# Projecting the values of all batches and heads ahead of the attention units, 256 columns at a time

**Trace summary.** One profiled execution on the slowest core, in us unless ns is written; L12 is line 12 of the kernel. 1 busy time (PEld: TensorE's weight loads), 2 busy tenths in 40 slices (PEclk: granted clock), 3 DMA queues, 4 the chain that ended last, 5 costly groups with the idle time before them and its releaser, 6 DMA issues. The chain is left out here.

```text
span 1395.0 us, 23805 instructions
## 1 busy us (share of the span) xinstructions
PE 1165.9 (84%) x6194; PEld 530.8 (38%) x6195; DVE 922.0 (66%) x1743; ACT 672.8 (48%) x1291; POOL 420.4 (30%) x391
## 2 busy tenths in 40 slices
PE   5599989989999998999899899999798839998000
PEld 3023323333332332333233233332496528887000
DVE  4588777877877777687687678783276654444344
ACT  1046656665665666566566567677332202222012
POOL 4313314133141331413224042100121435551775
PEclk9579999999999999999999999999898959999555
DMA  2532240331404124033240403504450015554344
GB/s 93 107 46 49 39 94 17 58 86 23 70 21 84 44 41 93 12 63 78 28 74 14 91 29 46 104 2 138 136 152 31 1 36 146 152 151 118 93 137 134
DMA packets 67754, 102.12 MB, mean 73 GB/s; under 512 B 10592, under 2 KB 57312, under 8 KB 64608
## 3 DMA queue, kind: packets, MB, share of 16 engines
q1 hardware_dynamic: 60768, 82.48, 25.9%
q0 software_dynamic: 6912, 18.88, 5.2%
HBM read 69.61 MB, written 31.46 MB: 72 GB/s over the span
## 5 line engine op out<-in xcount | busy, mean ns | idle before, releaser
L466 DVE TENSOR_REDUCE halfmax<-rowmax_ps 128x1 f32<-128x512 f32 x1024 | 635.3, 682 | 208.5 <-PE rowmax_ps L288 207.9
L431 ACT ACTIVATE probs<-scores_ps 128x512 f32<-128x512 f32 x1024 | 531.4, 608 | 347.5 <-PE scores_ps L299 326.6
L288 PE MATMUL rowmax_ps<-k_st,q_st 96*128 96x512 bf16 x1024 | 403.2, 395 | 33.6 <-DMA q_st<-parts_dram 17.5
L299 PE MATMUL scores_ps<-q_st,k_st 98*128 98x512 bf16 x1024 | 390.8, 385 | 29.8 <-ACT probs L431 19.2
L311 PE MATMUL acc_ps<-probs,v_sb 128*32 128x512 f32 x2048 | 278.0, 615 | 0.1
L299 PEld LDWEIGHTS scores_ps<-q_st,k_st 98*128 98x128 bf16 x1024 | 100.0, 98 | 293.8 <-ACT probs L431 171.8
L288 PEld LDWEIGHTS rowmax_ps<-k_st,q_st 96*128 96x128 bf16 x1024 | 100.7, 98 | 170.3 <-DVE halfmax L466 77.2
L550 POOL TENSOR_TENSOR term_c<-raw,cos_sb 128x512 f32<-128x512 f32 x31 | 39.4, 1269 | 308.2 <-DVE swapped L460 308.2
L1080 POOL DMA_INDIRECT rows<-rows_dram,fetch_ids x80 | 75.8, 948 | 74.2 <-PE rows_t_ps L1105 40.6
L1116 PE MATMUL gate_up_ps<-weights,rows_t 128*128 x320 | 79.1, 391 | 4.5 <-issue 4.5
L255 PE MATMUL misc_ps<-xt_sb,w_sb 128*128 128x512 f32 x128 | 72.4, 693 | 11.2 <-DMA xt_sb<-in_x_t 7.3
(11 more groups left out here) (145 smaller groups left out, 1017.7 us busy)
## 6 DMA issues: line engine op xcount, KB each, us to landing
parts_dram<-part SPq DMA_DIRECT2D x192, 64.0 KB
k_st<-parts_dram SPq DMA_DIRECT2D x96, 128.0 KB, 4.6
q_st<-parts_dram SPq DMA_DIRECT2D x96, 128.0 KB, 7.6
out_dram<-result SPq DMA_DIRECT2D x40, 256.0 KB, 2.2
xt_sb<-in_x_t SPq DMA_DIRECT2D x9, 1024.0 KB, 6.4
weights<-in_gate_up SPq DMA_DIRECT2D x2, 2048.0 KB, 10.1
x_q<-in_x SPq DMA_DIRECT2D x8, 512.0 KB, 5.0
rows_dram<-x SPq DMA_DIRECT2D x8, 512.0 KB, 3.1
```

Of the source, the lines that this page charges most:

```text
L288: nc.tensor.matmul(rowmax_ps[r % BANKS][:, :], q_st[par][0:ROWS, qt // 4, g, qt % 4 * P:(qt % 4 + 1) * P], k_st[par][0:ROWS, g, kh * HALF: ...
L299: nc.tensor.matmul(scores_ps[i % BANKS][:, :], k_st[par][:, g, s % KT * P:(s % KT + 1) * P], q_st[par][:, s // KT, g, :], start=True, stop ...
L431: nc.scalar.activation(probs[vs % 2][:, g, :], scores_ps[(vs * HG + g) % BANKS][:, :], ACT.Exp, scale=SCALE).then_inc(probs_ready, EXP_COUNT)
L466: nc.vector.tensor_reduce(halfmax[:, qt % 4, g, kh:kh + 1], rowmax_ps[r % BANKS][:, :], AX.X, ALU.max, negate=True).then_inc(rowmax_read, 1)
```

**Starting point.**

| what | before |
|---|---|
| time, median of 3 runs | 1399.5 us (1396.39 to 1404.37) |
| profiled execution: time, span | 1396.91 us, 1395.0 us |
| busy share of the span: PE, DVE, ACT, POOL | 84%, 66%, 48%, 30% |
| PE busy and granted clock, 35 to 70 us | 19.52 of 35.00 us, 0.52 |
| the same, 70 to 105 us | 34.26 of 35.00 us, 0.80 |
| the same, 560 to 840 us | 265.11 of 280.00 us, 0.98 |
| DVE and ACT busy, 560 to 840 us | 210.69 us, 173.19 us |

**Computes.**

```python
# x: (4, 1024, 256), w_qkv: (256, 768), 16 heads of 16
qkv = (x @ w_qkv).reshape(B, L, 3, H, HD)
q, k, v = qkv[:, :, 0], qkv[:, :, 1], qkv[:, :, 2]
q = rope(transpose(q)); k = rope(transpose(k)); v = transpose(v)
att = softmax(einsum('bhqd,bhkd->bhqk', q, k) * scale)
out = einsum('bhqk,bhkd->bhqd', att, v)
return transpose(out).reshape(B, L, D) @ w_proj
...
x = layernorm(x + attention(x)); x = layernorm(x + experts(x))
```

**Patch.** The value columns of the weights get a buffer of their own (`wv_sb`). `project_v` no longer belongs to a unit: it makes a chunk of two row tiles for all 16 heads, with four matmuls of 256 columns into a `scores_ps` bank, and there are 16 chunks for the four batches. Three come ahead of the opening pass, one within its projections, and twelve after its first twelve steps. ACT copies each chunk into `attn`, the buffer of the attention output, where a unit's slice stands until POOL has placed it in `v_sb`. The x of batches 1 to 3 is loaded early, into the buffers of the probabilities (`early_x`). The value projections inside the 14 units that had one are gone, and `v_raw` with them.

```diff
-        w_sb = sb("w_sb", [P, 2, 3 * HG * HD])
+        w_sb = sb("w_sb", [P, 2, 2 * HG * HD])
+        wv_sb = sb("wv_sb", [P, 2, D])
-        v_raw = sb("v_raw", [P, KT, HG, HD])
+        early_x = [probs[p][:, :, :].rearrange("p g n -> p (g n)").rearrange("p (c t) -> p c t", c=2) for p in range(2)]
+        v_of = attn[:, :].rearrange("p (b u t c) -> p b u t c", b=B, u=GROUPS, t=KT)
...
@@ sync: unit @@
-                    sp.wait_ge(v_ready, u + 3)
+                    sp.wait_ge(qk_ready, u * 2 + 6)
                     load_w(u + 3)
                     if par:
+                        if not this:
+                            sp.wait_ge(v_ready, CHUNKS)
                         load_x((u + 3) // GROUPS % B)
+                        if not this:
+                            sp.wait_ge(v_ready, 2 * CHUNKS)
+                            load_early_x(3)
@@ sync: start @@
             sp.dma_start(sin_sb[:, :], sin_t).then_inc(consts, 16)
-            sp.wait_ge(v_ready, 1)
+            for c in range(2):
+                load_wv(c)
+            load_early_x(1)
+            load_early_x(2)
+            sp.wait_ge(qk_ready, 2)
             load_w(1)
@@ tensor @@
-            def project_v(v):
-
-                for t in range(KT):
+            def project_v(i):
+
+                batch, t2 = i // CHUNKS, i % CHUNKS * 2
+                if i % CHUNKS == 0:
+                    if batch == 0:
+                        pe.wait_ge(wv_loaded, 2 * 16)
+                    else:
+                        pe.wait_ge(early_loaded[(batch - 1) % 2], (batch + 1) // 2 * 16)
+                source = xt_sb[:, :, :] if batch == 0 else early_x[(batch - 1) % 2]
+                if i >= BANKS:
+                    pe.wait_ge(v_copied, i - (BANKS - 1))
+                for t in range(2):
                     for c in range(2):
-                        last = nc.tensor.matmul(misc_ps[:, t * HG * HD:(t + 1) * HG * HD], xt_sb[:, c, t * P:(t + 1) * P],
-                                                w_sb[:, c, 2 * HG * HD:3 * HG * HD], start=(c == 0), stop=(c == 1))
+                        last = nc.tensor.matmul(scores_ps[i % BANKS][:, t * D:(t + 1) * D], source[:, c, (t2 + t) * P:(t2 + t + 1) * P],
+                                                wv_sb[:, c, :], start=(c == 0), stop=(c == 1))
                 last.then_inc(v_ready, 1)
...
+                if first and i == 0:
+                    pe.wait_ge(v_copied, B * CHUNKS)
...
-                    pe.wait_ge(v_copied, 1)
+                    pe.wait_ge(raw_copied, 2)
                     project_qk(1, 0, 0)
+                    project_v(3)
                     pe.wait_ge(raw_copied, 3)
                     project_qk(1, 0, 1)
-                    pe.wait_ge(raw_copied, 4)
-                    project_v(1)
...
                         if more:
                             rowmax_scores(w, wpar, ws, g, first=opening)
+                    if opening and s - CUT < (B - 1) * CHUNKS:
+                        project_v(CHUNKS + s - CUT)
...
-                    if s == CUT + 6 and this and after:
-                        pe.wait_ge(raw_copied, u * 2 + 6)
-                        project_v(u + 2)
...
-            pe.wait_ge(raw_copied, 2)
-            project_v(0)
+            for i in range(BANKS):
+                project_v(i)
             units(pe, unit)
@@ scalar @@
-            def copy_v(v, first=False):
-                act.wait_ge(v_ready, v + 1)
-                if not first:
-                    act.wait_ge(v_placed, v)
-                nc.scalar.copy(v_raw[:, :, :, :].rearrange("p t g d -> p (t g d)"), misc_ps[:, :]).then_inc(v_copied, 1)
+            def copy_v(i):
+                act.wait_ge(v_ready, i + 1)
+                batch, t2 = i // CHUNKS, i % CHUNKS * 2
+                nc.scalar.copy(v_of[:, batch, :, t2:t2 + 2, :].rearrange("p u t c -> p t u c"),
+                               scores_ps[i % BANKS][:, :].rearrange("p (t u c) -> p t u c", t=2, u=GROUPS)).then_inc(v_copied, 1)
...
@@ gpsimd: place_v @@
-                wait_apart(pool, (v_cleared, 4), (v_copied, v + 1), *([] if first else [(pv_done, (v - 1) * STEPS)]))
-                nc.gpsimd.tensor_copy(v_sb[par][:, :, :, 0:HD], v_raw[:, :, :, :]).then_inc(v_placed, 1)
+                pool.wait_ge(v_copied, CHUNKS if first else B * CHUNKS)
+                if not first:
+                    pool.wait_ge(pv_done, (v - 1) * STEPS)
+                nc.gpsimd.tensor_copy(v_sb[par][:, :, :, 0:HD], attn[:, bass.ds(v * (KT * HG * HD), KT * HG * HD)]
+                                      .rearrange("p (t g d) -> p t g d", g=HG, d=HD)).then_inc(v_placed, 1)
```

More of the change, by code:

```diff
@@ L19 @@
 BANKS = 3
+CHUNKS = KT // 2
 EXP_COUNT = 2
@@ L113, in attention @@
         w_loaded = sem("w_loaded")
+        wv_loaded = sem("wv_loaded")
         x_loaded = sem("x_loaded")
+        early_loaded = [sem(f"early_loaded{p}") for p in range(2)]
         qk_ready = sem("qk_ready")
@@ L178, in load_w, with load_wv, load_early_x @@
             def load_w(v):
-                sp.dma_start(w_sb[:, :, :], w_units[v % GROUPS].rearrange("(c p) n -> p c n", p=P)).then_inc(w_loaded, 16)
+                sp.dma_start(w_sb[:, :, :], w_units[v % GROUPS, :, 0:2 * HG * HD].rearrange("(c p) n -> p c n", p=P)).then_inc(w_loaded, 16)
+            def load_wv(c):
+                sp.dma_start(wv_sb[:, c, :].rearrange("p (u n) -> p u n", u=GROUPS),
+                             w_units[:, c * P:(c + 1) * P, 2 * HG * HD:3 * HG * HD].rearrange("u p n -> p u n")).then_inc(wv_loaded, 16)
+            def load_early_x(batch):
+                p = (batch - 1) % 2
+                sp.dma_start(early_x[p], x_t[batch].rearrange("(c p) t -> p c t", p=P)).then_inc(early_loaded[p], 16)
             def load_x(batch):
@@ L354, in unit @@
                         project_qk(u + 2, pair_of(u, par), 1)
-                    if s == CUT + 6 and this and after:
-                        pe.wait_ge(raw_copied, u * 2 + 6)
-                        project_v(u + 2)
                     if s == 11 and this:
                         if after:
-                            pe.wait_ge(v_copied, u + 3)
+                            pe.wait_ge(raw_copied, u * 2 + 6)
                         else:
@@ L417, in unit @@
                 if not this:
+                    copy_v(3)
                     copy_raw(1, 0)
                     copy_raw(1, 1)
-                    copy_v(1)
                     part_hi(1, 0)
@@ L432, in unit @@
                                                  scale=SCALE).then_inc(probs_ready, EXP_COUNT)
+                    if not this and s - CUT < (B - 1) * CHUNKS:
+                        copy_v(CHUNKS + s - CUT)
                     if s == CUT + 1 and this and after:
@@ L440, in unit @@
                     if s == CUT + 7 and this and after:
-                        copy_v(u + 2)
                         part_hi(u + 2, 1)
@@ L447, in _ @@
             copy_raw(0, 1, first=True)
-            copy_v(0, first=True)
+            copy_v(0)
             act.wait_ge(second_roped, 1)
@@ L451, in _ @@
             part_hi(0, 0, first=True)
+            copy_v(1)
+            copy_v(2)
             units(act, unit)
```

**Outcome.** The edit saved 3.9% of the run time.

The changed kernel takes 1345.7 us (median of 4 runs, 1342.33 to 1346.89) against 1398.72 us before (median of 4): a ratio of 0.9611, 95% interval 0.9577 to 0.9645, 53 us less. The profiled execution took 1346.04 us, its span is 1344.1 us.

A forecast was written before the change was run, and what follows sets the result against it. PE was taken to set the pace inside the units, and DVE's 2.4 us of maxima to compete with PE in opening steps. 1399.5 - 51 + 13.5 = 1362 us; predicted 1361 us, range 1348 to 1378.

The forecast's parts named there:

- 51 us for the value projections: In 14 units: the step holding the value projection takes 6.51 us, not 2.84; removing 3.67 us each saves 51 us.
- 13.5 us for the chunks: Opening: three chunks at half clock cost 9 us, eight at full clock 3.5, early x loads 1; 13.5 us come back.
- the rest of a unit: Inside a unit: the step after the projection again takes 2.84 us, so the projection's place is worth 3.67 us.
- a chunk of 256-column matmuls at 1.98 us: Opening: a chunk's 1,024 moving columns, like half a query and key projection, take 1.98 us at full clock, 3.63 at half.
- the early loads: While the parts of unit 0 go out: 2 MB of early x in flight add 1 us.
- three chunks at the half clock: Among the opening's steps: three of eleven chunks run at half clock, PE 5.4 us a step, 3 over DVE; 9 us.
- 0.7 us a step and not 0.4: Opening steps at full clock: PE needs 2.9 us with a chunk, 0.4 more than DVE's 2.4 for the maxima.
- The chunks that the prediction counted as nearly free: Before the opening's steps: four or five of 16 chunks fall where PE waits for unit 0's stacks, at nearly no cost.

**Why the prediction was right in direction and too slow by 15 us.**

The forecast of 1361 us was the time before, less 51 us for the value projections that are gone from 14 units, plus 13.5 us for the chunks that replace them in the opening. 1345.7 us were measured. The main gain came in the way that was forecast. Two steps failed, by some 7 us each: the rest of a unit was taken as unchanged without the projection, so what the copy of its result held up was put at nothing; and the opening was sized at 13.5 us, where the trace shows 6.7.

- **What made the kernel faster.** TensorE sets the pace in a unit, and its 3.6 us of value projection are gone from 14 of them. With those matmuls alone put back in the units the kernel took 1394.24 us, 48.5 us more than the changed kernel's 1345.7 and nearly all of the 53 us by which it beats 1398.72. The prediction's 51 us for this term was sound.
- **Why it comes back cheaper in the chunks.** The prediction took a chunk of 256-column matmuls at 1.98 us; in the trace it is 1.89. With a chunk's worth of wide matmuls added to each unit, the unit lost 1.8 us, against 3.6 us for the same columns 64 at a time. The narrow form has 32 weight loads, which took 3.65 us, 0.114 us from one to the next, and its matmuls took hardly longer (3.79 us); the chunk needs 8 loads. That the loads set the narrow form's pace is read from these rows and was not tried alone. The Trainium skill (TensorE: Matmul & The Clock Gate, section "LDWEIGHTS (loading the stationary operand)") counts a load by its columns alone, which gives an estimate of 128/1.2 = 107 ns; the measured 114 ns from load to load lie close to that, though the profile gives a single one of these loads 0.19 us.
- **First step that failed: the copy.** The prediction took the unit's gain from the step that holds the projection and the next one, 3.67 us, and took the rest of the unit as unchanged. The half of a unit (eight of its 16 steps) that held the projection became 3.99 us shorter. ACT's copy of the projected values (0.62 us) had held up the cast behind it, with that POOL's split into bf16 parts, and POOL's last operation then stood in the way of a DVE operation on 16 elements (1.15 us before, 0.67 after), for which PE waited. With such a copy alone put back, DVE's operation took 1.18 us again, that half of the unit 0.4 us more and the kernel 6.2 us more (1351.94). The two steps that the prediction read stood ahead of this wait. From the middle of unit 0 (half of the first unit done) to the end of the attention the gain was 58.3 us, not 51. Of these 7.3 us the missed 0.3 to 0.4 us in 14 units makes 4.5 to 5.7; the rest lies in halves into which a stretch of half clock falls.
- **Second step that failed: the opening.** The prediction charged 12.5 us for the chunks and 1 for the early loads; by the middle of unit 0 the trace shows 6.7: 9.2 from first maximum to first scores, less 1.6 by an earlier start and 0.9 in the first steps with scores. The prediction took three chunks at the half clock, because a projection 22 us into the kernel before still ran at half. But the granted clock there is 1.00 from 16 to 20 us, 0.57 from 22 to 25, after PE had stood idle for 2.5 us, and 1.00 again from 26: the clock had risen early and dropped in a gap. In the changed kernel, where chunks fill this gap, that projection took 1.88 us and not 3.63. In the changed opening it was full 5 us after PE began on the maxima, with one chunk slow (3.56 us). The ten others cost more than was forecast, 0.7 us a step and not 0.4: TensorE runs only three banks ahead, so DVE, done with them during the chunk, idles 0.64 us until the next maxima arrive. The last step, without a chunk, gave 1.0 us back.
- **The clock as a gain, which the prediction left out.** With the eleven chunks among the first maxima cut to one matmul of 64 columns each (the values of batches 1 to 3 left out) the kernel took 1337.62 us, and its opening ran at the half clock to its end and 6 us into the scores. The steps from the first scores to the middle of unit 0 took 31.5 us with the short chunks and 29.8 us with the full ones: 1.8 us of the chunks' cost comes back. The kernel before took 30.7 us for these steps, so 0.9 of it counts in the change.
- **The early loads.** The prediction charged them 1 us. Unit 0's first maximum came 1.6 us earlier instead, 48.89 against 50.48 us: ACT's first cast for the stacks (queries and keys as unit 0 loads them) started at 19.01 and not 20.45 us, since the copy of the first values ahead of it in ACT's queue started at 17.86 and not 19.97 us. This is read from the two traces and was not tried alone. The chunks that the prediction counted as nearly free, ahead of the first maximum, did not hold it back.
- **What stays open.** In the halves of units without half clock the account closes: the matmuls alone made them 3.6 us longer and the copy alone 0.4, 4.0 together, as much as the change took off. That the two add up is not shown, since they were not put back together. Over the kernel they cost 48.5 and 6.2 us, 54.7 together. The kernel before was 53 us slower although its way to the middle of unit 0 is 6.7 us shorter, so 59.7 are to be explained, and 5 are left over. Between the first and the last copy of the accumulator less is missing: the matmuls alone add 48.0 us there and the copy 8.3, 56.3 of 58.3. The clock has a part in this: from 110 to 930 us the half clock was granted for 23.9 us in the kernel with the matmuls, and for 30.7 in the kernel before and in the changed one. The starts differ as well: the kernel with the copy reached the middle of unit 0 1.7 us sooner than the changed one, and its second projection, 12 us into the kernel, took 1.98 us and not 3.78. The rest was not settled.

**What to carry to other kernels.**

Where one engine sets the pace, work moved to a place where another engine does is worth its full length, but read the gain over a whole period: the engine that copies the result may hold up a chain that ends steps later. The same columns in a quarter of the issues cost half as much here (1.83 against 3.62 us). Before a slow matmul is taken for a warm-up, look at the granted clock in short stretches around it: here the chunks in an under-used stretch brought the full clock after 5 us and not 33, and after a gap of 2.5 us the clock was at half.

**What the runs showed of the hardware that was not expected.**

- A DVE operation of 16 elements per partition with both ends in SBUF waited for a POOL operation on 512 elements and ended 0.04 to 0.05 us after it, whether it had begun 0.02, 0.05 or 0.54 us behind POOL's start (1.18, 1.15 and 0.67 us long); its shortest in these traces is 0.18 us. The Trainium skill (SBUF — State Buffer, section "Terms", "shared port pair") says that DVE and GpSimd take a pair of ports by an exclusive lock for a whole instruction, the loser blocked; these traces agree.
- PE counted as busy for 31.78 of 33 us kept the half clock: in that stretch its 512-column matmuls started 0.6 us apart, at DVE's pace, with scores and maxima at half clock following each other 0.43 us apart when nothing held them back. With the chunks in between, the full clock came 5 us after PE began. Busy time in the profile does not tell the two apart.
